# The last batch's head sum as diagonal-mask matmuls, and three weight splits placed earlier on GpSimd

## What was changed

The last batch's head sum is done on PE: mask column md[:, h, e] times the 128 x 128 identity gives a diagonal fp16 matrix, and its product with out[:, h, :] adds the masked head to z's columns e in PSUM. ACT builds the 40 diagonals of tile 0, DVE the 40 of tile 1, in steps 5 to 8. The heads are split into fp16 halves, so there are two matmuls of 64 columns to each diagonal, 160 in all, issued two heads of each tile at a time. ACT copies z of tile 0 from PSUM and DVE that of tile 1; the latents' splits are put between. On POOL, chunks 6 to 8 are split ahead of the ring, and the fp16 identity is made early. The new semaphores and the places of the new tiles are left out below but for the core.

```diff
@@ -198,17 +198,17 @@
...
-              (0, (2, E1, HD1), F32), (2 * E1 * HD1, (3, I, HD1), F32),
+              (0, (2, E1, HD1), F32), (2 * E1 * HD1, (3, I, HD1), F32), (0, (I, G1, P), F16),
...
-              (0, (I, HD1), F32), (0, (I, HP2, P), F32),
+              (0, (I, HD1), F32), (I * HD1, (I, HD1), F16), (I * HD1 * 3 // 2, (I, HD1), F16), (0, (I, HP2, P), F32),
...
@@ -575,8 +580,8 @@
 
 
             def turn_z(b, i):
-                if isinstance(b, int) and i == 1:
-                    pe.wait_ge(s.z_last, 1)
+                if isinstance(b, int):
+                    pe.wait_ge((s.z_first, s.z_last)[i], 1)
                 else:
                     pe.wait_ge(s.z_sum, b * I + (i + 1))
                 for c in range(3):
@@ -590,6 +595,23 @@
                     w = min(P, E1 * DH1 - c * P)
                     ins = pe.matmul(bank_pj[i][:, 3 * P:3 * P + D], m.zT[0:w, c, :], m.wo0[0:w, c, :], start=(c == 0), stop=(c == 2))
                 ins.then_inc(s.wo_ready, 1)
+
+            def z_heads(o):
+
+                pe.wait_ge(s.ho_halves, o + 1)
+                pe.wait_ge(s.diag_act, 2 * o + 2)
+                pe.wait_ge(s.diag_dve, 2 * o + 2)
+                if o == 0:
+                    pe.wait_ge(s.x2_ready, B * I)
+                for i in range(I):
+                    for h in (2 * o, 2 * o + 1):
+                        for e in range(E1):
+                            for part, half in enumerate((m.hoh, m.hol)):
+                                first, last = h == 0 and e == 0 and part == 0, h == H1 - 1 and part == 1
+                                ins = pe.matmul(bank_pj[i][:, e * DH1:(e + 1) * DH1], m.diag[:, i, h * E1 + e, :],
+                                                half[:, i, h * DH1:(h + 1) * DH1], start=first, stop=last, skip_group_check=True)
+                    if o == H1 // 2 - 1:
+                        ins.then_inc(s.z_heads, 1)
 
             def turn_latents(batches):
                 pe.wait_ge(s.exp_done, B * H1 + RING)
@@ -631,9 +653,11 @@
                         project_z(b, 1)
             for h in range(HEAD_STEPS, STEPS):
                 step(B - 1, h, False)
-                if h == STEPS - 1:
-                    turn_latents(range(B - 1))
-            pe.wait_ge(s.x2_ready, B * I)
+                if h > HEAD_STEPS and h % 2 == 0:
+                    z_heads(h // 2 - 3)
+            turn_latents(range(2))
+            z_heads(3)
+            turn_latents(range(2, B - 1))
             for i in range(I):
                 turn_z(B - 1, i)
                 project_z(B - 1, i)
@@ -715,13 +739,22 @@
                         copy_z(b, 0)
                     if h == 4:
                         copy_z(b, 1)
+            act.wait_ge(s.z_sum, (B - 1) * I)
+            act.wait_ge(s.const, 3)
             for h in range(HEAD_STEPS, STEPS):
                 step(B - 1, h, False)
-                if h == STEPS - 1:
-                    for b in range(B - 1):
-                        latent_high(act, b)
-            for i in range(I):
-                copy_z(B - 1, i)
+                for head in range(2 * (h - HEAD_STEPS), min(2 * (h - HEAD_STEPS) + 2, H1)):
+                    for e in range(E1):
+                        n = head * E1 + e
+                        ins = act.activation(m.diag[:, 0, n, :], m.identh[:, :], ACT.Copy, scale=m.topm[:, (B - 1) * I, G1 + n:G1 + n + 1])
+                    ins.then_inc(s.diag_act, 1)
+            latent_high(act, 0)
+            act.wait_ge(s.z_heads, 1)
+            act.activation(m.z[:, 0, :], bank_pj[0][:, 0:E1 * DH1], ACT.Copy).then_inc(s.z_first, 1)
+            latent_high(act, 1)
+            copy_z(B - 1, 0)
+            latent_high(act, 2)
+            copy_z(B - 1, 1)
 
         def latent_high(act, b):
             act.wait_ge(s.lat_ready, b + 1)
@@ -818,18 +851,23 @@
                     for hh in range(2):
                         ins = dve.tensor_tensor(dst[:, hh, :, :], O[:, hh, :, 0:DH1], wide(den[:, 2 * hh:2 * hh + 2], DH1), ALU.mult)
                     ins.then_inc(s.O_free, 1)
+                    if isinstance(b, int) and b == B - 1:
+                        r = slice(2 * o * DH1, (2 * o + 2) * DH1)
+                        dve.wait_ge(s.O_free, b * O1 + (o + 1 + RING))
+                        ch.link(dve.tensor_copy(m.hoh[:, :, r], m.ho[:, :, r]))
+                        dve.tensor_tensor(m.hol[:, :, r], m.ho[:, :, r], m.hoh[:, :, r], ALU.subtract).then_inc(s.ho_halves, 1)
                 for c in chunks3[2]:
                     gate_products(b + 1, c, SUMS + b * GROUPS + c // E1)
                 if more:
                     for k in turns_of(h):
                         split_qk(b + 1, k)
 
-            def copies_z(b, i, z_group, in_ring=True):
+            def copies_z(b, i, z_group):
                 if i == 0:
                     dve.wait_ge(s.O_free, b * O1 + (O1 + RING))
                 dve.wait_ge(s.prod_free, z_group - 1)
                 md = m.topm[:, b * I + i, G1:2 * G1].rearrange("p (h e) -> p h e", h=H1)
-                for e in range(E1 - ACT_E if in_ring else E1):
+                for e in range(E1 - ACT_E):
                     ins = dve.tensor_tensor(heads8(m.prod[:, i, e, :]), heads8(m.ho[:, i, :]), wide(md[:, :, e], DH1), ALU.mult)
                 ins.then_inc(s.z_ready, 1)
 
@@ -867,26 +905,28 @@
                 add_x2(b, 1)
             ch.end_loop(B - 1)
             early = range(B - 1)
+            dve.wait_ge(s.z_sum, (B - 1) * I)
+            dve.wait_ge(s.const, 3)
             for h in range(HEAD_STEPS, STEPS):
                 step(B - 1, h, False)
+                for head in range(2 * (h - HEAD_STEPS), min(2 * (h - HEAD_STEPS) + 2, H1)):
+                    for e in range(E1):
+                        n = head * E1 + e
+                        ins = dve.tensor_scalar(m.diag[:, 1, n, :], m.identh[:, :], m.topm[:, (B - 1) * I + 1, G1 + n:G1 + n + 1], None, ALU.mult)
+                    ins.then_inc(s.diag_dve, 1)
                 k, r = divmod(h - HEAD_STEPS, 2)
                 if r == 0 and 0 < k < 3:
                     latent_norm(dve, early, k - 1)
                 if r == 0 and k < 2:
                     latent_stats(dve, stats, early, k)
-            z_group = SUMS + (B - 1) * GROUPS
-            for i in range(I):
-                copies_z(B - 1, i, z_group + i, False)
-
-            dve.wait_ge(s.z_ready, B * I)
-            t = m.prod[:, 1, :, :].rearrange("p e (h c) -> p e h c", h=H1)
-            ch.link(dve.tensor_tensor(t[:, :, 0:4, :], t[:, :, 0:4, :], t[:, :, 4:8, :], ALU.add))
-            ch.link(dve.tensor_tensor(t[:, :, 0:2, :], t[:, :, 0:2, :], t[:, :, 2:4, :], ALU.add))
-            dve.tensor_tensor(m.z[:, 1, :].rearrange("p (e c) -> p e c", e=E1), t[:, :, 0, :], t[:, :, 1, :], ALU.add).then_inc(s.z_last, 1)
-            for b in early:
-                latent_split(dve, b, bank_S[b % 2])
-            for i in range(I):
-                add_x2(B - 1, i)
+
+            latent_split(dve, 0, bank_S[0])
+            dve.wait_ge(s.z_heads, 2)
+            dve.tensor_copy(m.z[:, 1, :], bank_pj[1][:, 0:E1 * DH1]).then_inc(s.z_last, 1)
+            latent_split(dve, 1, bank_S[1])
+            add_x2(B - 1, 0)
+            latent_split(dve, 2, bank_S[0])
+            add_x2(B - 1, 1)
 
         def pool_b(pool, ch, rstd, split):
             def sums(b, k):
@@ -912,18 +952,12 @@
                 n = (B - 1) * I if k < 2 else I
                 rstd(k + 1, m.mv[:, 0:n, 1], m.rs[:, 0:n], s.x2_var, s.x2_rstd)
 
-            def attend(b, more):
-                if more:
-                    for k in range(SUMS):
-                        sums(b + 1, k)
-                else:
-                    for k in range(2):
-                        latent_rstd(k)
-                        split(N_W1 + 2 + k)
-                for i in range(I if more else 1):
+            def attend(b):
+                for k in range(SUMS):
+                    sums(b + 1, k)
+                for i in range(I):
                     pool.wait_ge(s.z_ready, b * I + (i + 1))
-                    if more:
-                        pool.wait_ge(s.z_masked, b * I + (i + 1))
+                    pool.wait_ge(s.z_masked, b * I + (i + 1))
                     t = m.prod[:, i, :, :].rearrange("p e (h c) -> p e h c", h=H1)
                     ch.link(pool.tensor_tensor(t[:, :, 0:4, :], t[:, :, 0:4, :], t[:, :, 4:8, :], ALU.add))
                     ch.link(pool.tensor_tensor(t[:, :, 0:2, :], t[:, :, 0:2, :], t[:, :, 2:4, :], ALU.add))
@@ -933,15 +967,19 @@
 
             for k in range(SUMS):
                 sums(0, k)
+            for n in range(N_W0, N_W1):
+                split(n)
             with pool.Fori(0, B - 1) as b:
                 ch.loop(b, POOL_STEPS_B)
-                attend(b, True)
+                attend(b)
             ch.end_loop(B - 1)
-            for n in range(N_W0, N_W1 + 2):
-                if n == N_W1:
-                    pool.wait_ge(s.pj_ready, B * X1)
```

(30 more changed lines are left out.)

## The computation

```python
# second block, x: (4, 256, 128), H, E, DH, K = 8, 5, 64, 3
ss, sd = sigmoid(x @ Ws), sigmoid(x @ Wd)          # (b, t, H, E)
md = topk_mask(sd, K)                              # 0 or 1
q = einsum('bthed,bthe->bhtd', (x @ Wq), sd * md)  # k and v likewise, with ss
attn = softmax(einsum('bhid,bhjd->bhij', q * DH ** -0.5, k))
out = einsum('bhij,bhjd->bihd', attn, v)
o5 = einsum('bthd,dm->bthm', out, Wo).reshape(b, t, H, E, DIM)
x = x + tanh(g_ffn[0]) * einsum('bthem,bthe->btm', o5, md)
# third block: queries from layernorm(x), keys and values from ctx and layernorm(x), 16 heads of 64
x = x + tanh(g_xattn[1]) * xattn(ctx, mask, layernorm(x), ...)
# fourth block: top-1 of 8 experts
```

## Baseline

| | before |
|---|---|
| time, median of 3 (us) | 727.02 (726.68 to 727.25) |
| profiled execution: time / span (us) | 725.79 / 724.0 |
| PE busy | 569.9 us (79%) |
| DVE busy | 509.7 us (70%) |
| ACT busy | 334.3 us (46%) |
| POOL busy | 378.6 us (52%) |
| chain that ended last | PE 52%, DVE 26%, issue 8%, POOL 6%, ACT 5% |
| steps 5 to 11 of the last batch begin on PE | 343.2 us |
| last residual of the second block is added (DVE L839) | 396.2 us |

### One profiled run, no edit

The page is one execution under the profiler, slowest core; times in us unless marked ns, Lnnn a source line. Parts: engine busy times, 40 slices in busy tenths (PEclk is TensorE's granted clock), DMA queues, the critical chain, the costliest instruction groups (busy, mean ns, idle before and its releaser), DMA issues.

```text
span 724.0 us, 15285 instructions
## 1 busy us (share of the span) xinstructions
PE 569.9 (79%) x5579; PEld 381.0 (53%) x5579; DVE 509.7 (70%) x1033; ACT 334.3 (46%) x709; POOL 378.6 (52%) x325
## 2 busy tenths in 40 slices
PE   5399756699678849867314788999999999878897
PEld 5277622254344425435212355667667667666785
DVE  4836899849946973992596767776776776777653
ACT  2433200132172154226201657886887787634554
POOL 5513444606653744647957355666776666742221
PEclk9999986959957966985755889999999999999999
DMA  7310010000000000000411000000000000000000
GB/s 198 95 37 30 30 30 0 0 1 1 1 2 0 0 0 0 0 0 0 145 58 30 0 2 2 2 2 2 2 2 2 2 2 2 2 1 3 2 4 29
DMA packets 14171, 13.07 MB, mean 18 GB/s; under 512 B 3120, under 2 KB 11936, under 8 KB 14112
## 3 DMA queue, kind: packets, MB, share of 16 engines
q1 hardware_dynamic: 14112, 12.25, 5.8%
HBM read 11.72 MB, written 0.52 MB: 17 GB/s over the span
## 4 chain that ended last, share of the span: by engine, by line
PE 52%; DVE 26%; issue 8%; POOL 6%; ACT 5%; DVEq 1%; DMA 1%; ACTq 0%; SPq 0%; POOLq 0%
DVE work L775 6%; PE banks L1094 5%; PE banks L2015 4%; PE banks L1105 4%; PE banks L506 3%; DVE work L833 2%; PE banks L1079 2%; PE banks L1010 2%; PE banks L1012 2%; PE banks L1011 2%; PE banks L1123 2%; PE banks L1125 2%; PE banks L1124 2%; PE banks L508 2%; PE banks L507 2%
## 5 line engine op out<-in xcount | busy, mean ns | idle before, releaser
L1427 POOL TENSOR_TENSOR attn<-work,attn 128x512 f16<-128x512 f32 (+1 forms) x96 | 141.9, 1480 | 87.2 <-ACT attn L1234 87.0
L775 DVE TENSOR_TENSOR work<-banks,gatev 128x512 f32<-128x512 f32 x120 | 79.2, 683 | 16.0 <-PE banks L508 15.6
L1327 DVE TENSOR_REDUCE nmax<-banks 128x2 bf16<-128x1024 f32 x64 | 77.9, 1217 | 2.8 <-PE banks L1079 1.7
L506 PE MATMUL banks<-weights,xbTh 128*128 128x512 f16 x120 | 49.9, 416 | 29.6 <-DVE work L775 27.8
L1231 ACT ACTIVATE work<-banks,maskbias 128x512 f32<-128x512 f32 x64 | 44.2, 691 | 40.7 <-PE banks L1105 40.7
L2015 PE MATMUL banks<-ident,work 128*128 128x128 f32 x276 | 51.9, 325 | 9.5 <-DVE work L2215 3.0
L903 POOL TENSOR_TENSOR work<-work 128x512 f32<-128x512 f32 x24 | 30.7, 1279 | 53.2 <-DVE work L775 50.9
L1123 PE MATMUL banks<-work,attn 128*128 128x65 f16 x512 | 50.7, 194 | 1.6 <-POOL attn L1427 1.1
L1123 PEld LDWEIGHTS banks<-work,attn 128*128 128x128 f16 x512 | 47.5, 98 | 8.2 <-POOL attn L1427 4.5
L1124 PE MATMUL banks<-work,attn 128*128 128x65 f16 x512 | 50.7, 195 | 0.0
L1125 PE MATMUL banks<-work,attn 128*128 128x65 f16 x512 | 50.6, 194 | 0.0
(11 more groups left out here) (322 smaller groups left out, 1874.8 us busy)
## 6 DMA issues: line engine op xcount, KB each, us to landing
stage<-in_L_ffn_w SPq DMA_DIRECT2D x8, 512.0 KB, 3.9
stage<-in_L_ffn_Wkv SPq DMA_DIRECT2D x4, 640.0 KB, 3.9
stage<-in_L_ffn_Wq SPq DMA_DIRECT2D x2, 640.0 KB, 4.6
xt<-in_x SPq DMA_DIRECT2D x1, 512.0 KB, 4.0
ct<-in_ctx SPq DMA_DIRECT2D x1, 512.0 KB, 5.3
wo<-in_L_xattn_Wo SPq DMA_DIRECT2D x1, 512.0 KB
stage<-in_L_xattn_Wv SPq DMA_DIRECT2D x1, 512.0 KB, 3.7
stage<-in_L_xattn_Wq SPq DMA_DIRECT2D x1, 512.0 KB, 3.5
```

Of the source, the lines that this page charges most:

```text
L506: pe.matmul(o, xh, wh, start=True, stop=False)
L775: dve.tensor_tensor(heads8(m.prod[:, k, e, :]), heads8(bank_pj[c % 2][:, :]), wide(g, DH1), ALU.mult).then_inc(s.prod_ready, 1)
L1327: dve.tensor_reduce(m.nmax[:, p % 2, i, :], banks[:, 6:8, :], AX.X, ALU.max, negate=True).then_inc(s.c_max_done, 1)
L1427: pool.tensor_tensor(m.Pl[:, p % 2, kts, :], m.Pf[:, kts, :], m.Ph[:, p % 2, kts, :], ALU.subtract).then_inc(s.c_P_lo, 1)
```

## Forecast, written ahead of the run

VectorE's queue was taken to set the end at the last batch's last heads. 17 us gained with the wait, less 12 for masks and half splits, plus 2 and 2, gave net 9: 727.0 to 718 us, range 713 to 722.5.

## Measured

The kernel now needs 1.0% less time.

The changed kernel takes 719.12 us (median of 5, 718.16 to 721.45) against 727.02 us (median of 5 as well, 726.68 to 727.25): a ratio of 0.9899, 95% interval 0.9876 to 0.9921. It is 7.9 us faster.

The account below looks back on a forecast made before the run.

Parts of the forecast that it names:

- VectorE's wait of 7.9 us, behind GpSimd's three weight splits, should go with them: Before VectorE's first normalization of the latents: its 7.94 us wait for GpSimd goes once the 9.7 us of splits move.
- From the last head to the last z, 13.7 us of products and sums become about 4.5: Last batch's end: half splits, 40 small matmuls and one copy replace products and sums; 9 us gained, 17 with the wait.
- 40 masks at 0.24 us, 9.6 us: VectorE's queue ahead of the last head: 40 diagonal masks add 9.6 us; the 7.9 us wait pays for two thirds of what is added.
- The forecast's way to slower: VectorE's masks run at 0.68 us beside GpSimd's splits, 27 us for 40, 18 more than counted, 736 us; slower given 0.04.
- three more half splits, 2.5 us: VectorE's queue ahead of the last head: three added half splits cost 2.5 us, beside the masks' 9.6 us.
- 2 us back from the normalizations: VectorE's normalizations, 0.68 us a tile while GpSimd was splitting, gain 2 us with fewer splits beside them.
- 2 because the latents' splits no longer stand between z and its projection: After the last z: the way to its projection gets 2 us shorter, without the latents' splits in between.
- its estimate of 9 us: Net gain on VectorE's path at the end of the last batch: 9 us, taking the kernel from 727.0 to 718 us.
- should cost nothing there: Three weight splits, 9.7 us, moved into a stretch where GpSimd idles 21.31 us waiting for products: no cost there.
- All that follows waits for this batch and should only move forward: Everything behind the last batch: it waits for this batch and only starts earlier; no cost counted.

## Afterwards

### Why the prediction was right, and where its terms were off

The forecast was 718 us (713 to 722.5), 9 us gained; measured were 719.1 us and 7.9 gained. The main cause of the gain is what was named: the chain on VectorE behind the ring (the loop over the batches) became 12.6 us shorter (53.2 to 40.5 us from the last residual of batch 2 to PE's first matmul of the third block). Below, "tail" is this stretch, and "rest" all that follows it. Term by term, the wait gave 7.9 us, the products and sums 10.0, the normalizations 3.1 and the way from the last z to the third block 4.8; the masks took 10.4 and three more half splits 3.3, which leaves 12.1 of the 12.6 us. Point by point:

**VectorE's wait of 7.9 us, behind GpSimd's three weight splits, should go with them.** Right. With the three weight splits moved and nothing else, the first normalization started without a wait and the tail fell by 8.9 us. The whole kernel gained only 2.7 us by it (ratio 0.9962, 0.9946 to 0.9977), for reasons further down.

**From the last head to the last z, 13.7 us of products and sums become about 4.5.** Right: 3.7 us. Not seen was why the old way was so slow: seven of the ten products took 0.68 us each, but three took 3.36, 2.01 and 1.36 us because GpSimd's sums ran beside them, 4.7 us in all. With the head sum on PE alone and the splits in their old place the tail fell by 5.0 us, and the kernel did not gain (0.9993, 0.9977 to 1.0009). The two parts overlap little: 8.9 + 5.0 = 13.9 us apart, 12.6 together.

**40 masks at 0.24 us, 9.6 us.** The total, 10.4 us, was close by luck. The row that the price was read from has eight such operations in 1.5 us, 0.19 us each; 0.24 us is how long one lasts, and they overlap. Masks with GpSimd still took 0.17 us each, 6.8 us for 40. The other 3.6 us are GpSimd's doing: while it splits a weight, a mask now and then is held until the GpSimd operation ends (1.10 and 2.13 us among eight of 0.24 to 0.25). The forecast's way to slower, 0.68 us for every mask, took such a mean for the price of each operation. The danger itself was real: with the three splits left behind the ring, ten masks took 6.30 us. Moving the splits kept it small and did not remove it. With the remaining splits put where VectorE is hardly held by them, the second ten masks fell from 4.44 to 1.70 us, the second normalization from 3.43 to 1.62, and the kernel took 712.4 us (ratio 0.9818, 0.979 to 0.9846), 5.8 us less than the changed kernel, 5.4 of them in the tail. So that much was left lying in the order of GpSimd's queue. The price of three more half splits, 2.5 us, was low: they took 3.3, for the third of them was held too.

**2 us back from the normalizations, and 2 because the latents' splits no longer stand between z and its projection.** Both low. The two normalizations gave 2.4 and 0.6 us, together 3.1; from the last z to the third block it went from 11.5 to 6.7 us, 4.8, because the latents' splits now stand between other steps. It is mainly by these two terms, 3.9 us over their sum, that the tail beat its estimate of 9 us.

**The three splits "should cost nothing there", ahead of the ring.** This step failed. They fit GpSimd's 21.3 us of idle time, but in all seven profiles with them at that place the stretch to its next sum took 22.95 to 23.2 us, in those without them 20.9 to 21.3. They stood beside two VectorE operations that read two SBUF tiles and lie on the path of the first step, the low halves of the values' fp16 split: 3.61 us and not 1.28. Held back until those were done, the same splits in the same idle time cost that stretch nothing (21.3 us again); the kernel's time did not show it (712.2 against 712.4 us). Idle time of the engine that takes the work was asked about, the engine beside it wasn't.

**"All that follows waits for this batch and should only move forward".** It moved forward and got longer by 0 to 2.5 us in the changed kernel (327.2 and 329.6 us in its two profiles, 327.1 to 327.3 in three of the kernel before). With the splits alone it was 5.3 us longer, twice, with the head sum alone 4.0 to 4.3 us, twice. The code and the number of instructions are the same (4036 matmuls, 453 on VectorE, 404 on ScalarE, 148 on GpSimd); what differs is the clock granted to PE at the start of the third block and around the change from the third block to the fourth, where PE has gaps: 0.50 and 0.79 of the full clock in place of 0.71 and 1.00 with the splits alone, and over the whole rest 39 us at the 1.2 GHz level in place of 16 to 17 (28 with the head sum alone, 22 and 20 in the changed kernel). This also accounts for two parts worth 2.7 and 0.3 us alone giving 7.9 together: it is not that the shortened stretches add up to more, the clock took less back. Why the fee is 5 us at one starting time and nothing at another is not settled: no run changed only the starting time. The Trainium skill, "TensorE: Matmul & The Clock Gate", section "What's actually happening", says that the chip's watching of PE runs free of the kernel, so that the same kernel can fall differently from run to run. The changed kernel bears that out, with times from 714.5 to 721.8 us in one set. The two or three profiles of each of the three other kernels (before, splits alone, head sum alone) do not, with the same rest to 0.4 us; but their executions spread too, as those with the head sum alone do, nine at 725.6 to 727.4 us and two at 723.2 and 723.4 with more of the clock granted (0.883 against at most 0.877).

So the tail gave 3.6 us more than the sum had it, and in the profiled pair 4.9 us went in three places that the sum held at nothing: 1.8 in the early stretch, 2.3 in the clock behind, and 0.8 net ahead of the early stretch and in the ring. Only the first of these is shown to come with the change each time. The rest of the changed kernel came out as long as before in its other profile, and the part ahead of the early stretch took 142.9 to 144.0 us in three profiles of the kernel before and 144.2 and 143.5 in two of the changed one. The mechanism was right and the number near by a balance of these, which is luck.

### What to carry to other kernels

Before work is moved into an engine's idle time, ask what the neighbour does there: a GpSimd operation held a copy, mask, normalization, product or subtraction of VectorE from SBUF to SBUF until it ended, so that a mask of 0.24 us took 2.13. Put it beside VectorE work that is fed from PSUM, or beside none, and look at single instructions, for a mean over ten hides the two that were held. That goes for a sum shared by two engines as well: GpSimd's half of the head sum cost VectorE's half 4.7 us. Judge a part of a change by the length of its own stretch in the trace as well as by the kernel's time; here a part that shortened its stretch by 8.9 us showed 2.7 us. When one queue is relieved, look who is next: taking 5.1 us of masks from VectorE gave 1.4 us of tail, because VectorE then waited 2.9 us more for ScalarE behind its masks, and 0.9 us more beside a GpSimd split.

### What the runs showed of the hardware

- A VectorE operation from SBUF to SBUF is held until a GpSimd weight split or sum beside it ends, and others get through between. Single 128x128 fp16 masks from SBUF: 0.24 us, held 1.10 and 2.13 us beside GpSimd operations of 1.14 and 2.12 us. Single 128x512 fp32 products of SBUF tiles: 0.68 us, held 3.36, 2.01 and 1.36 us beside sums of 3.26, 1.86 and 1.20 us. GpSimd's small reciprocal root (128x6, 1.38 us) held none: five masks beside it took 0.25 us each.
- Means and sums beside GpSimd's weight splits (each 1.05 + 2.12 us) come from this: ten masks 1.70 us alone, 4.38 to 6.30 beside; six fp32 normalizations of 128x128 1.62 alone, 3.24 to 4.07 beside; two 128x512 low halves from two SBUF tiles 1.28 and 3.61 us. Operations that read PSUM kept their time: the maxima over 128x512 took 0.66 to 0.69 us in both. So did six statistics of 128x128 that read SBUF, 1.25 us in both. The Trainium skill, "GPSIMD Engine Reference", section "Key points", says that GpSimd shares its SBUF interfaces with VectorE, with contention for VectorE instructions in a 2-port mode or with two SBUF inputs. The products and the low halves, which have two SBUF inputs, agree with this by the numbers above; in which mode the masks and normalizations ran, no trace here shows.
- The reverse is smaller: the split's subtraction took 2.12 us with VectorE on PSUM and 2.12 to 2.17 beside the masks, 2.22 beside the normalizations, one pair 1.49 + 2.43 beside the values' low halves, and GpSimd's three sums 3.26, 1.86 and 1.20 us beside the products where they took 2.89, 1.53 and 0.88 in the ring.
- A matmul of 64 columns with a fresh 128x128 diagonal kept PE busy for 0.058 us, the last 40 of them for 2.3 us, at a granted clock of 0.50 (the 1.2 GHz level).
- The same instructions of the third and fourth block took from 327.1 to 332.5 us, with 16 to 39 us of them at the 1.2 GHz level, and in two or three profiles each of three of the four repeated kernels that repeated to 0.4 us.
